# Per-head spread loads in contiguous rows, next sequence's gates on 128 partitions, and the front of its first chunks inside the attention tail

## The diff under test

- The first attention's spread: each of the six pieces of Q and K is stored whole in DRAM (part 0 three times for each of the two, and so on), and each pair of pieces is loaded by one transfer to 16 partitions with 16 KB of contiguous DRAM to a partition. Projection weights and biases are permuted once at the start, so that the rows of a head's channel are neighbours. The nested spread keeps its three stores and loads contiguous 8 KB to a partition. K goes first, and moves to SyncE's queue in the first attention (Q to ScalarE's).
- The next sequence's gates are computed on 128 partitions (half, chunk, head) of 64 tokens; beta comes out by token, so the turning matmuls go. Their matmuls come before the last three of the experts, and the elementwise steps stand around the norm and the projections of the first attention.
- SiLU, the four decays scans, the keys' matmuls and the first L of the next sequence stand at the end of the first attention and in its norm. Loads of gate values are issued in more and earlier pieces.

The core of the diff:

```diff
+        d1f = [Bn[:, 512 * i:512 * i + 512] for i in (18, 19, 29, 30)]
+        Dec = [Bn[:, 512 * i:512 * i + 512].rearrange("a (q t) -> a q t", q=8) for i in (33, 34, 26, 27)]
...
-        def spread(eng, b, t, split, wrote, sent, dst, width):
-
-            parts, order = ((qsp, Q_PARTS), (ksp, K_PARTS))[t]
+        def attn_spread(eng, b, t):
+
+            parts, order, rows_in, k0 = ((qsp, Q_PARTS, QXrow, 6), (ksp, K_PARTS, KXrow, 0))[t]
             for part in range(3):
-                eng.wait_ge(split.sem, split.at(b, 6 * t + 2 * part + 2))
-                eng.dma_start(part_d[3 * t + part, :, :], parts[part]).then_inc(wrote[3 * t + part].sem, 16)
-            for part in range(3):
-                eng.wait_ge(wrote[3 * t + part].sem, wrote[3 * t + part].at(b, 16))
-                src = part_d[3 * t + part, :, :].rearrange("(g x) t -> x g t", x=width)
+                eng.wait_ge(a_dve.sem, a_dve.at(b, k0 + 2 * part + 2))
                 for i in range(6):
                     if order[i] == part:
-                        eng.dma_start(dst[width * i:width * i + width, :, :], src).then_inc(sent.sem, 16)
+                        eng.dma_start(head_d[t, 128 * i:128 * i + 128, :], parts[part]).then_inc(a_wr[3 * t + part].sem, 16)
+            eng.wait_ge(f2_mm.sem, f2_mm.at(b, NE))
+            for g in ((0, 1, 2), (0, 2, 1))[t]:
+                for i in (2 * g, 2 * g + 1):
+                    stored = a_wr[3 * t + order[i]]
+                    eng.wait_ge(stored.sem, stored.at(b, stored.per))
+                eng.dma_start(rows_in[16 * g:16 * g + 16, :],
+                              head_d[t, 256 * g:256 * g + 256, :].rearrange("(x g) t -> x (g t)", g=16)
+                              ).then_inc(a_in[t].sem, 16)
+
+        def nested_spread(eng, b, t):
+
+            parts, order, rows_in, k0 = ((qsp, Q_PARTS, QHrow, 6), (ksp, K_PARTS, KHrow, 0))[t]
+            for part in range(3):
+                eng.wait_ge(b_dve.sem, b_dve.at(b, k0 + 2 * part + 2))
+                eng.dma_start(part_d[3 * t + part, :, :], parts[part]).then_inc(b_wr[3 * t + part].sem, 16)
+            for part in range(3):
+                eng.wait_ge(b_wr[3 * t + part].sem, b_wr[3 * t + part].at(b, 16))
+                for i in range(6):
+                    if order[i] == part:
+                        eng.dma_start(rows_in[16 * i:16 * i + 16, :],
+                                      part_d[3 * t + part, :, :].rearrange("(x g) t -> x (g t)", g=8)
+                                      ).then_inc(b_dma.sem, 16)
...
-                sp.wait_ge(g_dve.sem, g_dve.at(b, 16))
+                sp.wait_ge(gamma_ok.sem, gamma_ok.at(b, 1))
+                sp.dma_start(gmx_d.rearrange("h c q t -> (h c q) t"), gm).then_inc(gm_st.sem, 16)
+                sp.dma_start(gl_d.rearrange("h c q -> (h c q)").unsqueeze(1), gm[:, C - 1:C]).then_inc(gl_st.sem, 16)
+                sp.wait_ge(g_dve.sem, g_dve.at(b, 12))
+                sp.dma_start(eg_d.rearrange("h c q t -> (h c q) t"), EG).then_inc(eg_st.sem, 16)
+                sp.wait_ge(gm_st.sem, gm_st.at(b, 16))
                 for e in range(2):
                     for g in range(2):
-                        sp.dma_start(eg_d[tok_half(e, g), :, 4 * g:4 * g + 4, :].rearrange("c q t -> q c t"),
-                                     EGm[8 * e + 4 * g:8 * e + 4 * g + 4, :].rearrange("q (c t) -> q c t", c=NC)
-                                     ).then_inc(eg_st.sem, 16)
-                sp.wait_ge(gamma_ok.sem, gamma_ok.at(b, 1))
-                for e in range(2):
-                    sp.dma_start(gm_d[e, :, :, :].rearrange("c q t -> q c t"),
-                                 RT[8 * e:8 * e + 8, :].rearrange("q (c t) -> q c t", c=NC)).then_inc(gm_st.sem, 16)
-                sp.wait_ge(g_dve.sem, g_dve.at(b, 17))
-                sp.dma_start(gl_d, gl[:, :]).then_inc(gl_st.sem, 16)
-                sp.wait_ge(eg_st.sem, eg_st.at(b, 64))
-                sp.wait_ge(gm_st.sem, gm_st.at(b, 32))
-
...
+                                     gmx_d[tok_half(e, g), :, 4 * g:4 * g + 4, :]).then_inc(gm_re.sem, 16)
+                sp.wait_ge(eg_st.sem, eg_st.at(b, 16))
...
-                sp.wait_ge(f2_mm.sem, f2_mm.at(b, NE))
-                spread(sp, b, 0, a_dve, a_wr, a_dma, QX[0:48, :, :], 8)
+                attn_spread(sp, b, 1)
                 if follow:
                     gate_stores(b + 1)
+                    last_gammas(b + 1)
+                    first_decays(b + 1, 0)
...
-                spread(sp, b, 0, b_dve, b_wr, b_dma, QH[0:96, :, :], 16)
-                if follow:
-                    first_decays(b + 1)
+                if follow:
+                    first_decays(b + 1, 1)
+                    later_decays(b + 1)
+                nested_spread(sp, b, 0)
...
+                    sp.wait_ge(b_pv.sem, b_pv.at(b, 16))
+                    gammas(b + 1, 0, 0, 5)
                     sp.wait_ge(b_at.sem, b_at.at(b, 2))
-                    gate_loads(b + 1)
+                    gammas(b + 1, 1, 5, NC)
...
-                pe.matmul(ps[6][0:48, :], w("wab"), xn0[:, :], start=True, stop=True).then_inc(ab_mm.sem, 1)
+                for c in range(NC):
+                    for h in range(2):
+                        pe.matmul(ps[6][rows(h), 0:C], wag[:, 64 * h + 56 - 8 * c:64 * h + 120 - 8 * c],
+                                  xn0[:, C * c:C * c + C], start=(c == 0), stop=(c == NC - 1))
+                for c in range(NC):
+                    for h in range(2):
+                        mm = pe.matmul(ps[6][rows(h), C + 8 * c:C + 8 * c + 8], xn0[:, C * c:C * c + C],
+                                       wbt[:, h, :], start=True, stop=True)
+                mm.then_inc(ab_mm.sem, 1)
...
+                if follow:
+                    gates_in(b + 1)
                 fc2(NE - 3)
                 fc2(NE - 2)
                 fc2(NE - 1)
-                if follow:
-                    gates_in(b + 1)
...
-                for k, name in enumerate(("wq", "wk", "wv")):
+                for k, name in enumerate(("wk", "wq", "wv")):
                     pe.matmul(ps[2 + k][:, :], w(name), xn[:, :], start=True, stop=True).then_inc(a_mm.sem, 1)
                 keep_warm(12)
-                pe.wait_ge(a_dma.sem, a_dma.at(b, 12 * 16))
                 pe.wait_ge(a_dve.sem, a_dve.at(b, 12))
                 pe.wait_ge(a_act.sem, a_act.at(b, 1))
                 if follow:
-                    pe.wait_ge(g_dve.sem, g_dve.at(b + 1, 5))
+                    pe.wait_ge(g_dve.sem, g_dve.at(b + 1, 2))
+                    pe.wait_ge(g_act.sem, g_act.at(b + 1, 1))
...
-                            pe.wait_ge(a_kx.sem, a_kx.at(b, 2 * g + 2))
+                            pe.wait_ge(a_kx.sem, a_kx.at(b, 2 * g + 2 if g >= 4 else g + 5))
...
-                keep_warm(6, 6)
+                keep_warm(4, 6)
+                if follow:
+                    first_keys(b + 1)
                 pe.wait_ge(a_at.sem, a_at.at(b, 4))
                 pe.matmul(ps[4][:, :], w("wo"), att, start=True, stop=True).then_inc(a_wo.sem, 1)
-                if follow:
-                    token_columns(b + 1)
...
-                for k, name in enumerate(("qw", "kw")):
+                for k, name in enumerate(("kw", "qw")):
...
-                if follow:
-                    first_keys(b + 1)
...
+                keep_warm(10)
+                if follow:
...
+            def gate_exps(b):
+                sc.wait_ge(g_dve.sem, g_dve.at(b, 3))
+                sc.activation(td, ps[6][:, C:2 * C], ACT.Exp, scale=-1.0).then_inc(g_act.sem, 1)
+                sc.activation(tw, tna, ACT.Exp, scale=-1.0).then_inc(g_act.sem, 1)
+
...
-                    gate_beta(b + 1)
+                    gate_exps(b + 1)
                 layer_norm(b, 2)
+                if follow:
+                    gate_log(b + 1)
                 sc.wait_ge(a_mm.sem, a_mm.at(b, 3))
                 sc.activation(vT, ps[4][:, :], ACT.Identity, bias=w("bv")).then_inc(a_act.sem, 1)
-                sc.wait_ge(f2_mm.sem, f2_mm.at(b, NE))
-                spread(sc, b, 1, a_dve, a_wr, a_dma, KX[0:48, :, :], 8)
-                if follow:
-                    gates(b + 1)
+                if follow:
+                    gate_decay(b + 1)
+                attn_spread(sc, b, 0)
...
+                if follow:
+                    for i in range(4):
+                        conv_silu(b + 1, i)
                 sc.wait_ge(a_rs.sem, a_rs.at(b, 4))
                 layer_norm(b, 3)
-                spread(sc, b, 1, b_dve, b_wr, b_dma, KH[0:96, :, :], 16)
-                if follow:
-                    for i in range(4):
-                        conv_silu(b + 1, i)
...
+            def gate_logits(b):
+                ve.memset(gz, 0.0).then_inc(g_dve.sem, 1)
+                ve.wait_ge(ab_mm.sem, ab_mm.at(b, 1))
+                ve.tensor_scalar(ta, ps[6][:, 0:C], gat[:, 0:1], None, ALU.add).then_inc(g_dve.sem, 1)
```

(205 more changed lines are left out.)

121 lines of the change are left out of this document (45 added, 76 removed).

## The computation

```python
def layer(x):                                  # S = 512, D = 128
    # 1. gated delta rule, 16 value heads, in chunks of 64 tokens
    mixed = silu(causal_conv4(norm(x) @ W_qkv.T))
    beta  = sigmoid(norm(x) @ W_b.T)
    g     = -exp(A_log) * softplus(norm(x) @ W_a.T + dt_bias)
    x = x + rmsnorm(delta_rule(mixed, g, beta) * silu(norm(x) @ W_z.T)) @ W_out.T
    # 2. mixture of 15 experts (top 3) and a shared one
    x = x + experts(norm(x))
    # 3. attention, 16 heads of 8 channels; the heads are a plain reshape (heads, L, dh)
    #    of the (L, 128) projection, and each weighs V by the column sums of its softmax
    x = x + sum_attention(norm(x)) @ Wo + bo
    # 4. nested attention, 8 heads of 16 channels, four experts of 128, 64, 32, 16 channels
    return x + nested_attention(norm(x) * norm_w + norm_b) @ o_w
```

## Baseline

| | |
|---|---|
| time, median of 3 runs | 3544.13 us (3535.87 to 3553.97) |
| the profiled execution, its own time | 3536.06 us |
| its span | 3534.2 us |
| PE / DVE / ACT / POOL busy | 76% / 56% / 40% / 21% |
| chain that ended last, by engine | PE 60%, DVE 20%, DMA 8%, issue 6%, ACT 3% |
| largest DMA steps on that chain | parts_scratch<-arenaB 4%, arenaA<-parts_scratch 2% |

### Its profile

One profiled execution on the slowest core, in us unless ns is written; L12 is line 12 of the kernel. 1 busy time (PEld: TensorE's weight loads), 2 busy tenths in 40 slices (PEclk: granted clock), 3 DMA queues, 4 the chain that ended last, 5 costly groups with the idle time before them and its releaser, 6 DMA issues.

```text
span 3534.2 us, 90998 instructions
## 1 busy us (share of the span) xinstructions
PE 2673.2 (76%) x39684; PEld 1403.9 (40%) x39684; DVE 1981.9 (56%) x3532; ACT 1408.1 (40%) x3042; POOL 728.0 (21%) x828
## 2 busy tenths in 40 slices
PE   3489668897678976778867877778668797687976
PEld 1374125641256412663226522365223652246411
DVE  5446655476543765537655465545665467654354
ACT  2243534435333363333534435343353434344252
POOL 0221211222121221212213122131221212112220
PEclk7699869998699986999879988799887998789987
DMA  2201122011320203202031111311122011220111
GB/s 96 61 14 46 30 54 59 12 52 24 56 63 5 61 16 56 64 4 70 15 72 41 47 28 40 66 21 46 28 49 63 15 46 29 54 55 14 52 24 30
DMA packets 220957, 148.16 MB, mean 42 GB/s; under 512 B 160648, under 2 KB 205704, under 8 KB 215184
## 3 DMA queue, kind: packets, MB, share of 16 engines
q1 hardware_dynamic: 200208, 123.46, 14.6%
q10 hardware_dynamic: 20352, 18.88, 3.7%
HBM read 107.60 MB, written 34.66 MB: 40 GB/s over the span
## 4 chain that ended last, share of the span: by engine, by line
PE 60%; DVE 20%; DMA 8%; issue 6%; ACT 3%; SPq 2%; POOL 1%; ACTq 0%; DVEq 0%; POOLq 0%
PE bank L922 6%; PE bank L631 5%; DMA parts_scratch<-arenaB 4%; PE bank L984 4%; PE bank L910 3%; PE bank L860 3%; PE bank L650 3%; PE bank L851 3%; PE bank L852 3%; PE bank L963 3%; PE bank L576 3%; DMA arenaA<-parts_scratch 2%; PE bank L520 2%; PE bank L998 2%; PE bank L646 2%
## 5 line engine op out<-in xcount | busy, mean ns | idle before, releaser
L1222 ACT ACTIVATE arenaB<-bank,arenaB 128x512 f32<-128x512 f32 x512 | 346.6, 683 | 110.2 <-DVE arenaB L1631 103.6
L1631 DVE TENSOR_REDUCE arenaB<-bank 128x2 f32<-128x1024 f32 x256 | 312.0, 1222 | 111.1 <-PE bank L910 110.9
L1417 DVE TENSOR_TENSOR arenaB<-bank,W 128x256 f32<-128x256 f32 x384 | 159.8, 422 | 367.1 <-PE bank L631 361.2
L910 PE MATMUL bank<-arenaB 48*128 48x512 bf16 x512 | 175.7, 427 | 180.2 <-POOL arenaB L1809 159.7
L631 PE MATMUL bank<-arenaB 64*64 64x64 f32 x6144 | 246.7, 232 | 70.4 <-DVE arenaA L1459 51.7
L1360 DVE SCALAR_TENSOR_TENSOR arenaA<-bank,W,arenaA 128x511 f32<-128x511 f32 (+2 forms) x384 | 286.5, 748 | 21.9 <-ACT arenaA L1077 3.8
L922 PE MATMUL bank<-arenaB 128*1 128x512 f32 x1024 | 273.9, 629 | 27.8 <-DVE arenaB L1636 27.8
L1803 POOL TENSOR_TENSOR arenaB<-arenaB,arenaA 128x512 f32<-128x512 f32 x120 | 151.6, 1269 | 618.3 <-DMA arenaA<-comb_scratch 430.2
L650 PE MATMUL bank<-arenaB 64*64 64x64 f32 x6144 | 248.9, 231 | 35.5 <-issue 20.9
L1090 ACT ACTIVATE arenaB<-bank 128x256 f32<-128x256 f32 x384 | 146.4, 384 | 284.7 <-PE bank L650 223.6
L631 PEld LDWEIGHTS bank<-arenaB 64*64 64x64 f32 x6144 | 218.8, 145 | 95.5 <-DVE arenaA L1459 59.4
(11 more groups left out here) (228 smaller groups left out, 5322.8 us busy)
## 6 DMA issues: line engine op xcount, KB each, us to landing
arenaA<-comb_scratch SPq DMA_DIRECT2D x24, 1280.0 KB, 9.2
l_scratch<-arenaB SPq DMA_DIRECT2D x32, 512.0 KB, 2.6
arenaB<-gamma_scratch SPq DMA_DIRECT2D x16, 1024.0 KB, 10.2
arenaA<-parts_scratch SPq DMA_DIRECT2D x96, 128.0 KB, 5.0
arenaA<-parts_scratch ACTq DMA_DIRECT2D x96, 128.0 KB, 9.3
arenaB<-eg_scratch SPq DMA_DIRECT2D x32, 256.0 KB, 7.6
A<-l_scratch SPq DMA_DIRECT2D x512, 4.0 KB, 1.7
arenaB<-x_scratch SPq DMA_DIRECT2D x512, 4.0 KB
```

What stands on the lines that cost most here:

```text
L910: mm = pe.matmul(ps[PAIR_BANK[p % 3] + i % 2][:, :], KXe[u][0:48, 512 * (i % 4) + 128 * k:512 * (i % 4) + 128 * k + 128], QXe[u][0:48, 512 ...
L1222: ex = sc.activation(Ering[i % 8], ps[PAIR_BANK[p % 3] + t][:, :], ACT.Exp, bias=mcol[:, i % 8:i % 8 + 1], scale=-1.0, accum_out=zcol[:, i ...
L1417: ve.tensor_tensor(Wm[:, 4 * g:4 * g + 4, :], group(bank, g).rearrange("a (q t) -> a q t", q=4), mask, ALU.mult).then_inc(w_ev.sem, 1)
L1631: ve.tensor_reduce(mcol[:, 2 * (p % 4):2 * (p % 4) + 2], both(bank), AX, ALU.min).then_inc(a_m.sem, 1)
```

## A guess before measuring

Two chains from last split to first score were taken to bound each sequence: 23.2 us (first attention) and 20.7 us (nested). Savings of 104, 105, about 8 and 28 us, 245 in all, less 20, gave 3,320 us, range 3,250 to 3,400.

## Timing with the edit

Faster: a run takes 5.0% less time than it did.

The kernel takes 3369.95 us (median of 4 runs, 3362.85 to 3375.25) against 3547.32 us (median of 4 runs) before: a ratio of 0.9502, 95% interval 0.9469 to 0.9535. The profiled execution has a span of 3372.0 us (3534.2 before). The medians lie 177.4 us apart and the two spans 162.2, because the execution profiled before was one of the faster ones (3536.06 us) and the one after one of the slower (3373.81).

The account below looks back on a forecast made before the run.

Parts of the forecast that it names:

- first attention's spread: Ahead of the first attention: Q's stores 5 us and loads 5 us replace 23.2; 104 us saved in eight sequences.
- nested spread: Ahead of the nested attention: once SiLU, decays and L move, the start waits for the spread alone, estimated at 8 us.
- nested wait: Last split to nested start, 20.7 us: moved work and earlier K save about 15 us, seven times, 105; last sequence about 8.
- The way in which the forecast could have failed: DMA time goes by bytes: first spread about 31 us, tail work eats nested gain, about 3,600 us; slower given 0.03.
- Gate loads and delta rule: Start of the next sequence: token columns leave the path, gate loads leave the start; 4 us, seven times, 28 us.
- Gate products: Between the feed-forward and its norm: their cost, with slower DMA under more stores, gives back 20 us.

## Looking back

### Why the prediction was right, and where its terms were off

**Outcome.** 3,320 us was forecast, with a range of 3,250 to 3,400; 3,370 us was measured. In each attention VectorE splits Q and K into parts, the parts are stored in DRAM and loaded back by head (the spread), and only then can the first score run. The two waits from the last split to the first score were forecast to fall, and they did. The main cause of the gain is the nested attention's wait, which fell by 64 us over eight sequences (155.5 to 91.4 us), mostly because the next sequence's SiLU no longer stands behind K's stores on ScalarE's queue: with SiLU and what follows it put back there and Q split first again, the wait was 139.0 us and the kernel took 3424.8 us. The first attention's wait gave 38.5 us, the stretch from the last exponential to the nested split 19 us, the delta rule's stage 29.5 us. The forecast added up to 225 us; the medians lie 177 us apart, the two traced executions 162. The mechanism of the nested wait was at work; one of the two largest terms, the first attention's spread, came out at little more than a third of its size and in part for another reason, and the width of the range held the total. That much is luck.

**The nested wait, forecast: about 15 us in seven sequences, from moving SiLU, decays and L into the attention's tail, with K earlier.** The stage sums give 64 + 19 us, about 12 us a sequence, near the forecast. Of the nested wait's 64 us the reason was only half told. The wait was long because SiLU stood on ScalarE's queue behind the stores of K, and K was split last. Moving that work away removes the wait, but so does splitting K first, which frees ScalarE's queue by the time that Q's split ends. With the work put back and K first the kernel took 3377.5 us; with the work moved and Q first, 3375.5 us; with both undone, 3424.8 us; as changed, 3370.0 us. The two are worth 55 us together, and the second of them, whichever it is, next to nothing. Both undone still leaves a nested wait of 139.0 us and not 155.5: on the chain the store takes 5.88 us in place of 6.71, and VectorE's scans and L 6.5 us in place of 8.2. What shortened these was not tested.

**The nested spread, forecast at 8 us by its longer rows, was mis-sized.** It takes 11 us. Nor did the last sequence get 8 us of it: its nested wait is 11.40 us before and 11.35 us after, with 1 KB pieces and with 8 KB rows. Both go to 16 partitions at a time.

**The first attention's spread, forecast at 10 us in place of 23.2 (5 for the stores of Q, 5 for its loads), was the term that failed.** A store of 12.2 us and a load of 5.9 us stand on the chain; the wait from last split to first score is 19.7 us in place of some 24, so 38.5 us were saved and not 104. Three steps of the estimate were wrong:

- It took the length of the rows for the cause. The load that it was estimated from, 1 MB in long rows in 10.2 us, goes to 64 partitions at a time, the first attention's loads before to 8, so the two differ in more than their rows. With rows of 16 KB kept, and 8 partitions to a load as in the kernel before, the kernel took 3428.7 us, 59 us more, and the wait was longer than before the change (206.5 us over eight sequences, 193.3 before). What helped is that a load now goes to 16 partitions: the DMA engines are 0.97 busy during such loads, 0.56 with 8 partitions in the kernel before and 0.55 with 8 partitions and long rows. The Trainium skill says so on its page "DMA: Bandwidth & Descriptors", in "Why a DMA increments its semaphore by 16 and not by 1": a transfer runs on the largest number of engines, up to 16, that divides both sides' slowest dimension. The trace agrees: about half the engines are busy with 8 rows (0.56 and 0.55). Long rows did raise the rate of such loads, from 62 to 90 GB/s, but by themselves they did not shorten the wait. Spreading the 16 partitions over 48 changed the wait by 0.2 us: 15.7 against 15.9 us in the last sequence.
- It let Q's stores run alone. They are under way together with K's loads, and land in 7.7 us (median), where K's own stores, which come first, land in 1.8. The page of the kernel before had the same difference, then with Q first on SyncE's queue and K on ScalarE's:

```profile
parts_scratch<-arenaB SPq DMA_DIRECT2D x48, 128.0 KB, 1.7
...
parts_scratch<-arenaB ACTq DMA_DIRECT2D x48, 128.0 KB, 7.1
```

That slower loads hold Q's stores up shows in the last sequence, which stores no gates: with K's and Q's loads made slower, at 8 partitions, Q's store on the chain took 12.76 us in place of 8.13.
- It left out the gates. Their values are now ready at the end of the split, so SyncE stores them (rows of 256 bytes and single values of 4) while Q's stores and loads are under way. With those stores held until Q had landed, the store on the chain fell from 12.23 to 7.70 us, the waits by 29.1 us in all, and the kernel to 3346.5 us. The trace of that run points to one of them: 128 single values of 4 bytes, half a kilobyte, took 8.5 us to land after Q's spread was through, and the 32 KB stored just ahead of them 1.5 us. That these alone did it is not shown; no run changes them by themselves. The Trainium skill's page "DMA: Bandwidth & Descriptors", in "Queues, rings and completion order", says that a completion is written only after all earlier writes of that DMA engine, across its queues. The late completion of ScalarE's stores agrees with it (12.23 us beside the gates' stores), but no run separates this from DMA engines that are merely busy with the small pieces.

The way in which the forecast could have failed, that DMA time goes by bytes and the doubled stores make the spread longer, did not come true: the wait fell. What the doubled stores cost was not tested by itself. K's six, which have the DMA engines to themselves, land in 1.8 us each (median).

**Gate loads and delta rule, forecast: 28 us.** Sequences two to eight save 31.7 us there, the first one loses 2.2 us; no run tests which part of the change did it. **Gate products, forecast: part of 20 us given back.** The gates' 32 small matmuls ahead of the last expert matmuls cost 2.1 us in seven sequences (14.7 us), and 10.1 us come back in the stage behind them. There VectorE waits 1.29 us in place of 2.22 for the norm's first matmul, since the old gate matmul no longer stands ahead of it, and its first split waits for one projection in place of two.

### What to carry to other kernels

Before a transfer is given longer rows, see how many of the 16 DMA engines it keeps busy: here 16 partitions in place of 8 was worth 59 us. Longer rows raised the rate of loads to 8 partitions from 62 to 90 GB/s and left the nested attention's wait, at 16 partitions, where it was (11.40 and 11.35 us). When two tensors go the same way one after the other, count the second one's stores beside the first one's loads: 7.7 us here, where the first one's stores took 1.8. Work that waits behind a queue can be moved away, or the queue can be freed earlier; here either one did nearly all that both did, and a run of each alone tells. And a result that is ready earlier starts its transfers earlier: place small stores by what they meet on the DMA engines, since one wait that held them back saved 23 us.

### What was not expected of the hardware

Small stores of one queue made the stores of another queue land late: 12.23 us beside the gates' stores, 7.70 us without them. A store of 128 single values of 4 bytes took 8.5 us to land when nothing of the attention's spread was under way, against 1.5 us for 32 KB in rows of 256 bytes issued just before. And 16 partitions spread over 48 load little faster than 16 neighbours: the last load took 6.64 us against 7.48, and the wait was 15.7 us against 15.9.
